# Second layer's queries in two chunks of 128, cross scores with keys on the rows, query weight turned by layout

### What does this kernel compute?

```python
# first layer: adaptive norm, rope on queries and keys
x = attn(h, h) + x          # 512 keys, rope(q), rope(k), softmax(q k^T / 8) v
x = attn(adaln(x), ln(context)) + x     # 32 keys, rope again
x = gelu(adaln2(x) @ ff_w1 + ff_b1) @ ff_w2 + ff_b2 + x
# second layer: no rope
x = attn(h, h, q1, k1, v1) @ o1_w + o1_b + x
x = attn(h, context, q2, k2, v2) @ o2_w + o2_b + x
a, gate = split(h @ ff_w1 + ff_b1); x = a * gelu(gate) @ ff_w2 + ff_b2 + x
```

### What does the change do?

The second layer's 256 queries become two chunks of 128, each with a tail of its own (output product, cross attention, feed-forward, store); queries are still projected for 256 at a time, and the second chunk's wait in eight more places. A chunk's exponentials of one head fit one PSUM bank, so that one copy (ScalarE's; VectorE's go) takes them. First-layer cross scores are made with the block-diagonal keys as weights and 256 queries as columns, copied by ScalarE, and turned by transposes. The second query weight arrives turned from DRAM, and its scale goes to the folded keys. The reciprocals of units 15 and 31 are spread by a transpose instead of through DRAM. Two low parts of first-layer weights move to GpSimd, a Newton step has two operations for each tile instead of three for all, some products start on the high part alone, the second layer's context is loaded turned, the warm products go from 35 pairs to 19, and all of STARTS is new. The diff, cut to its core:

```diff
 OWN = N * BATCH // CORES
 GT = 2
 W = GT * P
-CHUNKS_OF = (N // W, OWN // W)
+TILES_OF = (GT, 1)
+CHUNKS_OF = (N // W, OWN // P)
 UNITS = PAIRS * sum(CHUNKS_OF)
-OUT_PARTS = ((0, 6), (6, 8))
+OUT_PARTS = ((0, 7), (7, 8))
 SCALE = float(DH) ** -0.5
 EPS = 1e-5
-CHAIN = 12
+CHAIN = 10
 SINE_POOL = (0, 2, 4, 6)
 PJ_SLOTS = 4
 STAGES = 2
+SPREAD_BY_PE = (2 * PAIRS - 1, 4 * PAIRS - 1)
 CQ_RING = 4
 WARM_PRODUCTS = 2
...
+LOW_POOL = (1, 4)
...
+def tiles(li, n=1):
+
+    return range(GT if n == 0 else TILES_OF[li])
...
+def width(li):
+
+    return TILES_OF[li] * P
+
+
+def turned_parts(u):
+
+    return range(1 if layer(u) else KT // 2)
+
+
+def asked_by(u):
+
+    return u - PAIRS if layer(u) and chunk(u) else u
...
-def root_newton(dve, half_var, sq, y, step, n):
-
-    dve.wait_ge(step, n)
-    dve.tensor_tensor(sq, y, y, ALU.mult).then_inc(step, 1)
-    dve.wait_ge(step, n + 1)
-    dve.tensor_tensor(sq, sq, half_var, ALU.mult).then_inc(step, 1)
-    dve.wait_ge(step, n + 2)
-    dve.scalar_tensor_tensor(out=y, in0=sq, scalar=1.5, in1=y, op0=ALU.add, op1=ALU.mult).then_inc(step, 1)
-
-
-TURNED_BY_VECTOR = (
-    (0, 16, ()),
-    (16, 24, ((0, 1),)),
-)
-TURNED_DVE = {(u, h, kk) for first, end, parts in TURNED_BY_VECTOR for u in range(first, end) for h, kk in parts}
-WARMS = 35
+def root_newton(dve, half_var, sq, y, step, before, n):
+
+    k = y.shape[1]
+    for t in range(k):
+        col = slice(t, t + 1)
+        dve.wait_ge(step, before[t])
+        dve.tensor_scalar(sq[:, col], y[:, col], y[:, col], half_var[:, col], ALU.mult, ALU.mult).then_inc(step, 1)
+    for t in range(k):
+        col = slice(t, t + 1)
+        dve.wait_ge(step, n + t + 1)
+        dve.tensor_scalar(y[:, col], sq[:, col], 1.5, y[:, col], ALU.add, ALU.mult).then_inc(step, 1)
+
+
+WARMS = 19
...
+        def own_columns(li, c, t=None):
+
+            at = (c if li else 0) * P
+            return slice(at, at + width(li)) if t is None else slice(at + t * P, at + t * P + P)
...
             if x == "q":
-                return q_hi[:, i[0] % 2, :], q_lo[:, i[0] % 2, :]
+                u, p = i[0], i[0] % PAIRS
+                places = slice(p % 2, 3 + p, 2 + p - p % 2) if layer(u) else slice(u % 2 * GT, u % 2 * GT + GT)
+                return q_hi[:, places, :], q_lo[:, places, :]
...
-                    sp.dma_start(wq_raw, w128[li][:, columns_of(li, "cq")].rearrange("p (c d) -> p c d", d=D)
+                    sp.dma_start(wqT, w128[li][:, columns_of(li, "cq")].rearrange("p (c d) -> p c d", d=D)
                                  ).then_inc(cqw_in, 16)
...
-                    sp.dma_start(out_rows, x_own[:, :, :]).then_inc(x_stored, 16)
-            sp.wait_ge(x_stored, 16)
+                    sp.dma_start(out_rows[:, i[2], :], x_own[:, i[2], :]).then_inc(x_stored, 16)
+            sp.wait_ge(x_stored, 16 * CHUNKS_OF[1])
...
+            def weight_low(c):
+                hi, lo = weight(c)
+                pool.wait_ge(S["w_hi_made"], at("w_hi_made", "whi", c))
+                pool.tensor_tensor(lo, source(c), hi.bitcast(F32), ALU.subtract).then_inc(S["w_lo_pool"], 1)
...
-            def three(out, a_hi, a_lo, b_hi, b_lo):
+            def three(out, a_hi, a_lo, b_hi, b_lo, rows=None, turned=False):
 
                 pe.matmul(out, a_hi, b_hi, start=True, stop=False)
-                pe.matmul(out, a_lo, b_hi, start=False, stop=False)
+                if turned:
+                    pe.matmul(out, a_hi, b_lo, start=False, stop=False)
+                else:
+                    pe.matmul(out, a_lo, b_hi, start=False, stop=False)
+                if rows:
+                    pe.wait_ge(S["h_lo_made"], at("h_lo_made", "low", *rows))
+                if turned:
+                    return pe.matmul(out, a_lo, b_hi, start=False, stop=True)
                 return pe.matmul(out, a_hi, b_lo, start=False, stop=True)
...
-            def turn_query_weight(i):
-                claim("wqt", i)
-                pe.wait_ge(cqw_in, 16)
-                for j in range(4):
-                    ins = pe.transpose(pj("wqt", i)[:, j * P:(j + 1) * P], wq_raw[:, 4 * i + j, :], ident[:, :])
                 ins.then_inc(S["pj_full"], 1)
...
             def project_cross(c, p):
                 claim("cq", c, p)
                 need_weight(0, "cq", p * P)
-                need_norm(0, 1, c)
+                need_high(0, 1, c)
                 _, hi, lo = norm_buffers(0, 1, c)
                 cs = slice(p * P, p * P + P)
-                three(pj("cq", c, p)[:, 0:W], w_hi["cq"][:, cs], w_lo["cq"][:, cs], hi, lo).then_inc(S["pj_full"], 1)
+                three(pj("cq", c, p)[:, 0:W], w_hi["cq"][:, cs], w_lo["cq"][:, cs], hi, lo, (0, 1, c)
+                      ).then_inc(S["pj_full"], 1)
...
                     pe.wait_ge(S[lo], last(lo, [("lo_k", li, p, c) for c in (range(N // W) if li else (0,))]))
                 claim("sm", u, t)
-                out, ts = scores("sm", u, t), slice(t * P, t * P + P)
+                place = u % 2 * GT + t if li == 0 else 2 + p if chunk(u) else p % 2
+                out = scores("sm", u, t)
                 for n, (q, k) in enumerate(((q_hi, k_hi), (q_lo, k_hi), (q_hi, k_lo))):
                     for head in range(2):
-                        ins = pe.matmul(out[:, head, :], q[half(head), u % 2, ts], k[half(head), p, :],
+                        ins = pe.matmul(out[:, head, :], q[half(head), place, :], k[half(head), p, :],
                                         start=(n == 0), stop=(n == 2))
                 ins.then_inc(S["s_full"], 1)
...
             def turn_probs(u, head, kk):
                 claim("t", u, head, kk)
-                pe.wait_ge(S["exp_made"], last("exp_made", [("exp", u, t, head) for t in range(GT)]))
-                for k in range(2):
-                    for t in range(GT):
-                        kt, at_col = 2 * kk + k, k * W + t * P
+                pe.wait_ge(S["exp_made"], last("exp_made", [("exp", u, t, head) for t in tiles(layer(u))]))
+                keys_in = KT // len(turned_parts(u))
+                for k in range(keys_in):
+                    for t in tiles(layer(u)):
+                        kt, at_col = keys_in * kk + k, k * width(layer(u)) + t * P
                         ins = pe.transpose(pj("t", u, head, kk)[:, at_col:at_col + P],
                                            probs[:, u % 2, t, head, kt * P:(kt + 1) * P], ident[:, :])
                 ins.then_inc(S["pj_full"], 1)
...
             def recip_rows(u):
                 claim("r", u)
+                if u in SPREAD_BY_PE:
+                    pe.wait_ge(S["r_wide_made"], at("r_wide_made", "recip", u))
+                    for t in tiles(layer(u)):
+                        ins = pe.transpose(pj("r", u)[:, t * P:(t + 1) * P], r_wide[:, t, :], ident[:, :])
+                    ins.then_inc(S["pj_full"], 1)
+                    return
                 pe.wait_ge(S["recip_made"], at("recip_made", "recip", u))
-                pe.transpose(pj("r", u)[0:2 * GT, 0:P], recips[:, :], ident[:, :]).then_inc(S["pj_full"], 1)
+                k = TILES_OF[layer(u)]
+                pe.transpose(pj("r", u)[0:2 * k, 0:P], recips[:, 0:2 * k], ident[:, :]).then_inc(S["pj_full"], 1)
...
                 claim("av", u)
                 for kt in range(KT):
                     for head in range(2):
-                        turned = (u, head, kt // 2)
-                        if turned in TURNED_DVE:
-                            pe.wait_ge(S["pt_dve"], at("pt_dve", "tl", *turned))
-                        else:
-                            pe.wait_ge(S["pt_act"], at("pt_act", "tc", *turned))
-                        ins = pe.matmul(pj("av", u)[half(head), 0:W], v_sb[:, kt, 2 * p + head, :],
-                                        pT[:, u % 2, head, kt, :], start=(kt == 0), stop=(kt == KT - 1))
+                        pe.wait_ge(S["pt_act"], at("pt_act", "tc", u, head, kt * len(turned_parts(u)) // KT))
+                        ins = pe.matmul(pj("av", u)[half(head), 0:width(li)], v_sb[:, kt, 2 * p + head, :],
+                                        pT[:, u % 2, head, kt, 0:width(li)], start=(kt == 0), stop=(kt == KT - 1))
                 ins.then_inc(S["av_done"], 1)
...
-                for t in range(GT):
+                for t in tiles(li):
                     for p in range(first, end):
-                        ins = pe.matmul(pj("out", li, c, part)[:, t * P:(t + 1) * P], oT[:, p, t * P:(t + 1) * P],
+                        ins = pe.matmul(pj("out", li, c, part)[:, t * P:(t + 1) * P], oT[:, p, own_columns(li, c, t)],
                                         wo[:, p, :], start=(t == 0 and p == first), stop=(p == end - 1),
                                         skip_group_check=True)
...
-                    need_norm(1, 1, c)
+                    need_high(1, 1, c)
                     _, hi, lo = norm_buffers(1, 1, c)
-                    for t in range(GT):
+                    for t in tiles(li):
```

(110 more changed lines are left out.)

419 lines of the change are left out of this document (210 added, 209 removed), and 57 rows, old and new, of the table STARTS.

### Where does the old version spend its time?

The page is one execution under the profiler, slowest core; times in us unless marked ns, Lnnn a source line. Parts: engine busy times, 40 slices in busy tenths (PEclk is TensorE's granted clock), DMA queues, the critical chain, the costliest instruction groups (busy, mean ns, idle before and its releaser), DMA issues.

```text
span 318.0 us, 6215 instructions; the slowest of 8 cores (312.0 to 318.0 us)
## 1 busy us (share of the span) xinstructions
PE 285.8 (90%) x2068; PEld 222.9 (70%) x2068; DVE 202.4 (64%) x526; ACT 185.8 (58%) x452; POOL 84.0 (26%) x99
## 2 busy tenths in 40 slices
PE   8586899999989999999999968998989999995566
PEld 8564697666668577656788958987666766875456
DVE  2799735967774759674267998447657566345552
ACT  1325346998887798789511333428798968610322
POOL 2067644986982322520023101000000000000000
PEclk9989559999999999999999997979999999999789
DMA  6991111111012100010020035000000001100000
GB/s 145 315 269 44 34 40 45 33 53 34 20 45 58 50 18 21 29 55 19 27 77 2 0 73 161 2 23 10 2 8 28 17 20 29 22 19 0 2 0 16
DMA packets 10238, 14.81 MB, mean 47 GB/s; under 512 B 1632, under 2 KB 6368, under 8 KB 10208
## 3 DMA queue, kind: packets, MB, share of 16 engines
q1 hardware_dynamic: 9344, 13.10, 14.4%
q10 hardware_dynamic: 864, 1.32, 1.8%
HBM read 14.24 MB, written 0.18 MB: 45 GB/s over the span
## 4 chain that ended last, share of the span: by engine, by line
PE 70%; DVE 17%; issue 5%; POOL 3%; ACT 3%; DMA 1%; DVEq 0%; SPq 0%; ACTq 0%; POOLq 0%
PE pj_bank L964 12%; PE s_pair L954 12%; PE pj_bank L987 12%; PE pj_bank L814 5%; PE pj_bank L822 4%; PE pj_bank L999 4%; PE pj_bank L815 3%; PE pj_bank L816 3%; PE pj_bank L850 3%; PE pj_bank L1056 2%; PE s_pair L1025 2%; PE s_pair L1026 2%; PE pj_bank L880 1%; ACT probs L1223 1%; PE pj_bank L830 1%
## 5 line engine op out<-in xcount | busy, mean ns | idle before, releaser
L1223 ACT ACTIVATE probs<-s_pair,negmax 128x512 f32<-128x512 f32 x96 | 65.7, 688 | 12.0 <-DVE negmax L1446 10.9
L1446 DVE TENSOR_REDUCE negmax<-s_pair 128x2 f32<-128x1024 f32 x48 | 58.5, 1220 | 21.9 <-PE s_pair L954 21.6
L1233 ACT COPY pT<-pj_bank 128x512 f32<-128x512 f32 x88 | 48.9, 587 | 11.0 <-PE pj_bank L964 10.5
L964 PE MATMUL pj_bank<-ident,probs 128*128 128x128 f32 x384 | 52.9, 278 | 1.6 <-ACT probs L1223 1.4
L964 PEld LDWEIGHTS pj_bank<-ident,probs 128*128 128x128 f32 x384 | 42.3, 141 | 11.6 <-issue 7.7
L987 PE MATMUL pj_bank<-pT,v_sb 128*64 128x256 f32 x384 | 46.5, 385 | 0.0
L987 PEld LDWEIGHTS pj_bank<-pT,v_sb 128*64 128x64 f32 x384 | 25.5, 136 | 16.4 <-issue 4.1
L760 POOL TENSOR_TENSOR x_own<-x_own,bias_rows 128x256 f32<-128x256 f32 x2 | 1.4, 724 | 97.3 <-DVE h_f L1411 97.3
L954 PE MATMUL s_pair<-k_hi,q_hi 64*128 64x512 f32 x96 | 24.5, 506 | 0.1
L822 PE MATMUL pj_bank<-ident 128*128 128x128 f32 x140 | 23.2, 331 | 1.5 <-POOL ident L743 1.5
L1473 DVE TENSOR_TENSOR oT<-pj_bank,r_sb 128x256 f32<-128x256 f32 x24 | 10.2, 423 | 21.5 <-PE pj_bank L987 15.3
(11 more groups left out here) (188 smaller groups left out, 605.7 us busy)
## 6 DMA issues: line engine op xcount, KB each, us to landing
r_sb<-r_s SPq DMA_DIRECT2D x48, 64.0 KB, 2.6
stage<-w SPq DMA_DIRECT2D x11, 256.0 KB, 2.7
raw<-w ACTq DMA_DIRECT2D x5, 256.0 KB, 11.4
raw<-w SPq DMA_DIRECT2D x3, 384.0 KB, 11.8
wo<-wo SPq DMA_DIRECT2D x2, 512.0 KB, 8.7
rope_cs<-tables SPq DMA_DIRECT2D x1, 544.0 KB, 11.6
raw<-w SPq DMA_DIRECT2D x2, 256.0 KB, 10.2
raw<-w SPq DMA_DIRECT2D x1, 512.0 KB, 13.9
```

What stands on the lines that cost most here:

```text
L964: ins = pe.transpose(pj("t", u, head, kk)[:, at_col:at_col + P], probs[:, u % 2, t, head, kt * P:(kt + 1) * P], ident[:, :])
L1223: act.activation(probs[:, u % 2, t, head, :], scores("sm", u, t)[:, head, :], ACT.Exp, bias=negmax[:, u % 2, t, head:head + 1], accum_out= ...
L1233: act.copy(pT[:, u % 2, head, 2 * kk:2 * kk + 2, :], pj("t", u, head, kk).rearrange("p (k q) -> p k q", q=W)).then_inc(S["pt_act"], 1)
L1446: dve.tensor_reduce(negmax[:, u % 2, t, :], scores("sm", u, t)[:, :, :], AX_X, ALU.max, negate=True).then_inc(S["max_made"], 1)
```

### How long did it take before?

| | before |
|---|---|
| median of 3 runs | 325.99 us (325.13 to 334.17) |
| the profiled execution's time | 319.78 us |
| its span, slowest core (all cores) | 318.0 us (312.0 to 318.0) |
| TensorE matmul busy | 285.8 us (90%), 2068 instructions |
| VectorE busy | 202.4 us (64%) |
| ScalarE busy | 185.8 us (58%) |
| chain that ended last, by engine | PE 70%, DVE 17%, issue 5%, POOL 3%, ACT 3% |

### What did the forecast say?

TensorE was taken to bound the kernel where the change acts, except in the end, where products, softmax and normalisations wait for each other; -4 - 1.4 + 6 - 10 = -9.4 us gave 317 us, 309.5 to 325 with 8 chances in 10.

### Did it help?

New time over old: 1.025, so slower.

The changed kernel took 330.22 us (median of 4 runs, 327.19 to 333.32), the kernel before 325.56 us beside it (4 runs, 321.05 to 334.17): ratio 1.025, 95% interval 1.016 to 1.035. It is slower, by how much around 2% the interval leaves open; the forecast was 317 us.

The account below looks back on a forecast made before the run.

Parts of the forecast that it names:

- Cross scores with the keys as weights: First layer's cross scores: 64 products instead of 128, plus 16 transposes, save 5 us on TensorE, counted as 4 us less.
- Query weight: Turning of the query weight goes: 1.7 us of busy time, taken as 1.4 us less.
- Second layer's attention: Narrower value products cost 3 us more, reciprocal transposes 1, the first chunk's moved-in work 2: 6 us more.
- The estimate of 0.07 us: Second layer's value products of 128 columns: 256 at 0.07 us each cost 18 us for 15 before.
- the rival: Second layer's narrower value products keep 0.113 us each: 29 us, some 14 more, kernel 328 us; no chance of its own.
- The 3 us for reciprocals and for what moves in from the tail: Second layer's attention: 1 us for eight more reciprocal transposes, 2 for the first chunk's output product, normalisation and scores.
- Tail: After the last attention product: half as many rows save about 12 us, the first chunk's rest takes back 2: 10 less.
- The start: The order of the kernel's start changes too; nothing was counted for it.

### Why was the prediction wrong?

The prediction had 317 us, in a sum of four terms for four parts of the diff, and added that the order at the start changes too but counts nothing. The kernel took 330.2 us for 325.6 before (ratio 1.025, 1.016 to 1.035).

**What it left out is the main cause.** The diff replaces the whole table of places, and the prediction costed only the operations, not what stands next to what. Between the first layer's last cross-score product and its last feed-forward product ("the transition") the new order lets the gelus of chunk 0's feed-forward and the exponentials of chunk 1's cross softmax alternate on ScalarE. Each change loads a function table, 1.28 us: four loads in 8 us where before had one. TensorE waits 3 us for the last gelu, drops to half clock in that idle time or up to 2 us behind it, and stays there for 10 us on two cores and for 20 to 24 us on five. The transition went from 27.3 to 37.3 us (median of the cores), more than the whole loss of that core (7.9). Putting the two exponentials together, one number in one engine's order, made it 30.3 us and the kernel 321.4 us (ratio to before 0.994, 0.987 to 1.000). In an order with both exponentials ahead of all four gelus it was 29.3 us. That wins back the loss, but not the 9.4 us that were forecast; the rest is in the terms below.

How the 7 us divide between the load times and the clock can be read from cores with equally long half clock in the transition:

| half clock lasts | four loads | exponentials together, two loads |
|---|---|---|
| 6.8 us | 32.5 and 32.6 us (extra identity products in TensorE's wait) | 30.0 to 30.5 us |
| 10.2 us | 33.5 and 33.8 us | 31.5 us |
| 23.9 us | 37.6 us | none |

So the two loads more cost about 2 us, and the other 5 are half clock that lasts longer. Why it lasts 10 us on one core and 24 on another, behind the same wait, is open.

The Trainium skill's page "ScalarE: Activation LUTs", section "What ACT_TABLE_LOAD costs", gives 1283 ns for a load and, with a drain, 2.66 us for every switch of sets. The load agrees (1.28 us); the drain isn't seen here, as a load that starts at 191.30 us is followed by its gelu already at 192.59, and the copy ahead of it had ended at 191.28.

**Cross scores with the keys as weights, forecast -4.** The products are as cheap as said, 64 instructions at 0.11 us each at full clock, and there are half as many. The form also saved about what was said: in the kernel with the exponentials together, the time from the first scores of the attention to the first layer's last feed-forward product was 183.2 us (median of the cores), and with the scores back in their old form 186.9. The gain lies ahead of the last score product (152.9 for 155.8 us). In the transition, where the scores' copy and transposes stand ahead of the softmax, cores with 10.2 us of half clock show some 1 us against it (31.5 for 30.3 and 30.4), so that it is 2 to 4 us in all.

The new order took that back. The stretch from the last value product to the last score product grew from 22.2 to 25.7 us, although half of the score products had moved ahead of it, into the attention. The order puts chunk 0's cross attention and normalisation into it. VectorE is busy for eight to nine tenths of the slices from 164 to 189 us, and TensorE stands still for 1.6 us on the slowest core, until ScalarE has copied the projected queries, with half clock behind it. From the start of the kernel to the last cross-score product it is +1.6 us for a forecast of -4.

**Query weight, forecast -1.4.** Its 8 transposes ran from 192.3 to 195.6 us on one core of the kernel before, in the transition, which grew for the reason above, so that this term can't be read off. The stretch behind the transition is 1.6 us shorter (12.3 to 10.7) for another reason: of the second layer's key projections 36 instructions stood in it before and 21 do now, at 0.11 us each, the others ahead of it in the transition.

**Second layer's attention, forecast +6.** It was +2.9. The estimate of 0.07 us for a value product of 128 columns was near: 32 took 1.97 us, 0.062 each.

```profile
266.97 1.97 PE L1061 MATMUL pj_bank<-pT,v_sb 128*64 128x128 f32 x32
```

So the 256 cost 1.4 us more than the 128 before at 0.113, not 3. And the rival, 0.113 us each whatever the columns and 328 us, fell; that the time came out near it is chance. The 3 us for reciprocals and for what moves in from the tail were too much as well, though the first chunk's cross attention is there.

**Tail, forecast -10, measured -5.** The prediction halved each step with its rows (its terms add up to 11.4, which it called about 12, less 2). By the chains of both kernels, from the last value product on:

| step, us | before | forecast | after |
|---|---|---|---|
| to the first row maximum of the cross softmax | 10.1 | -3.3 | 8.7 |
| row maximum and softmax, to the first turn | 5.0 | -2.3 | 4.4 |
| turns and cross output product | 4.6 | -2.3 | 4.0 |
| to the first of the last chunk's feed-forward products | 6.8 | -2.5 | 6.3 |
| feed-forward products and the last product | 5.9 | -1 | 4.2 |

Three things are seen in these steps. A normalisation is a row of small VectorE operations, and most of its price doesn't go by rows: from the addition to the normalised rows it took 4.2 us before (284.83 to 289.06 us) and 3.5 after (315.86 to 319.40); one Newton step took 0.59 us before, in three operations for two tiles, and 0.56 after, in two for one. TensorE is at half clock from 306 to 323 us, so 4 transposes take 1.10 us and 8 cross output products 2.05, where 8 and 16 took 1.97 and 2.62 before. And chunk 0's rest takes back its share, as forecast: chunk 1's normalised rows are ready at 319.4 us but turned from 320.12 on, behind 21 products of chunk 0, and its own first product starts at 322.06 behind chunk 0's last. The feed-forward was 24 products of 256 columns and is now 48 of 128, and at 0.11 us at full clock and 0.21 at half the narrower ones cost as much each, unlike the value products.

A part of the diff that the prediction gave no term bears on the half clock: it leaves 8 instructions of warm products in the tail where before had 64, and half clock there went from 6.8 us on every core to 17 or more. But with 60 of them there again, and the exponentials together, half clock was down to 8 us and the tail took 28.0 us for 27.5. How much of the tail's missing 5 us is clock is not shown.

**The start, forecast 0.** The first scores come 5.5 us earlier, but the first layer's attention is 3.6 us longer. Work moved between the two and the stretch behind, so these numbers are no prices. In one of the eight cores of the profiled run, the one that ended last, the attention took 134.5 us instead of 127: after 1.03 us of idle time its TensorE ran at half clock from 29.4 to 49.9 us, fully busy. The same happened to one core in the kernel with the exponentials together, to three in that with the exponentials first and to five in that with more warm products, which have the same start. The kernel before has it too, for 14 to 17 us between 31 and 49 us on three of its cores, whose attention took 127 us for 124. So the difference of 6 us between the kernels with the exponentials together and first (321.4 and 327.4; by their ratios to before some 4 us) isn't put down to their orders. What decides which cores it hits, and how much of the loss is owed to it, is open; no warm products were added at the start.

So the step that failed was to take the sum over the changed operations for the sum over the kernel. Of the +17 us between the forecast of -9.4 and the +7.9 of the median core, 9.8 are the transition and the stretch behind it (+8.4 for the query weight's -1.4), 5.6 all that stands ahead (+1.6 for -4) and 5 the tail (-5 for -10, the term that halved by rows what isn't priced by rows); 3.1 at the second layer's attention (+2.9 for +6) go against them (9.8 + 5.6 + 5 - 3.1 = 17.3).

### What carries over to other kernels?

When a change rewrites the order of work, read what became neighbours on each engine, not only what was added: two functions of different tables that alternate on ScalarE cost a load each time, and here moving one step in one engine's order took the kernel from 330.2 to 321.4 us. Ask of each new wait whether TensorE idles through it, since the price is the idle time and then everything that runs at half clock behind it. When a step's rows are halved, halve only what is priced by its size: small VectorE operations on one column and narrow products have a price for each instruction. And before a stage of one kernel is compared with the same stage of another, check that it holds the same work: here half of the cross scores had moved out of the stage that bears their name.

### What did the hardware show that was not expected?

- Half clock outlasted its idle time by far. After 3 us of idle TensorE was at 0.50 from about 187 to 211 us on one core although busy all through, on another only from 190.4 to 200.6 us; at the start of core 7 from 29.4 to 49.9 us, while core 0 with the same program stayed at 1.00:

```profile
30.00:40.00 10.00, 10.00 (x38) 7.64 (x38) 5.83 (x17) 3.28 (x8) 6.63 (x7) 0.50 0.20 54
40.00:49.00 9.00, 9.00 (x41) 7.65 (x41) 4.99 (x10) 3.70 (x9) 4.96 (x6) 0.50 0.00 0
```

```profile
30.00:40.00 10.00, 9.87 (x76) 7.94 (x75) 9.52 (x23) 7.95 (x21) 9.77 (x11) 1.00 0.19 53
40.00:49.00 9.00, 9.00 (x86) 6.62 (x83) 6.59 (x12) 8.86 (x22) 8.37 (x9) 1.00 0.29 77
```

  The Trainium skill, page "TensorE: Matmul & The Clock Gate", section "What's actually happening", has the throttled state as the default, which activity releases. The fall around idle time agrees; behind the waits TensorE had an instruction in work all through, and the clock stayed down for another 23 us on core 6 and 20 us on core 7.
- The wait ahead of it can be short. In the changed kernel and those with the exponentials first and with more warm products, nine cores spent 20.5 us at half clock from about 29 us on, and each had been idle for 1.03 or 1.04 us just ahead; other cores with the same wait stayed at 1.00.
- Product width is a price only in some places: value products of 128 columns cost 0.062 us for 0.113 at 256, feed-forward products 0.11 us at 128 columns and 0.12 at 256.
